# A four-layer attention and expert kernel: own keys' products before the second expert layer, linear layers as plain fp32 products

## The chip, the cores and the metric

The kernel runs on all 8 cores of one Trainium2 chip. The batch of 16 sequences is divided, two sequences of 128 tokens to a core, and every core does the same work on its own two. The cores do not talk to each other. The metric is the device time in microseconds of the slowest core. The profile is that of one execution, read on the slowest of its cores.

## The reference, cut to what matters

```python
x = x + _L0_xattn_ref(_layernorm(x), ctx, ctx, Wc, bc)     # softmax attention over ctx, then @ Wc.T + bc
x = x + _L0_ffn_ref(_layernorm(x), ...)                    # 8 experts, top 2, and a shared one
x = x + _L1_xattn_ref(_layernorm(x), ctx, ctx)             # attention over ctx, no projection
x = x + _L1_ffn_ref(_layernorm(x), ...)                    # 32 experts, top 8 of 4 groups, shared
x = x + _L2_xattn_ref(_layernorm(x), ctx, Wq, Wkv_expand, Wout)
x = x + _L2_ffn_ref(_layernorm(x), w_gate_up, w_proj)      # ternary weights, bf16 rounding
x = x + _L3_xattn_ref(_layernorm(x), ctx, ctx)
x = x + _L3_ffn_ref(_layernorm(x), ...)                    # 8 experts, top 2, shared

def _L2_xattn_ref(q, latent_kv, Wq, Wkv_expand, Wout):
    qp = q @ Wq.T
    kv = latent_kv @ Wkv_expand.T
    k, v = jnp.split(kv, 2, axis=-1)
    ...                                                    # causal softmax attention, 16 heads
    return out @ Wout.T
```

x is 16 x 128 x 256, ctx 16 x 128 x 64, all fp32. The router choices (top 2, top 8) need nearly exact logits.

## The kernel before, in words

The eight steps are called A0, F0, A1, F1, A2, F2, A3, F3: attentions (A) and feed-forward layers (F). Four linear layers stand beside them: wc (the projection after A0), wq and wkv (queries, and keys and values, of A2; wkv are the "own keys") and wout (after A2). The five engines each run one program written out by hand, tied by semaphores. SP only starts DMAs, in a fixed order; an instruction that waits holds up all that is behind it on its engine.

Precision: a reduced format (F32R) is read by TensorE in one pass. Where more is needed, a value is split into a high part (a rounded copy) and a low part (the rest), and a product is three matmuls: high by high, high by low, low by high. Expert weights are loaded by SP into WS, ScalarE writes the high part WH (`split_high`, L661), GpSimd the low part WL (`split_low`, L538), and SP may load block idx + 4 into the same WS buffer when the low part of block idx is done (L397). The expert layers' inner loop is gate and up products (L1482, L1484: 12 matmuls a step) and a down product in plain fp32 (L1523, L1525), each of whose calls stands in the trace as two matmuls.

All linear weights come with one 1 MB load into LWRAW (L411). ScalarE and GpSimd split it in two parts: `linear_high` (L665) and `linear_low` (L545). Part 0 (gate0, wc) is split during A0, part 1 (the rest, 1616 columns) while F0 begins: ScalarE before `high("F0")`, GpSimd after the normalised rows of F0 are there and ahead of the low parts of expert blocks 4 to 7. SP waits for both low parts (`lwl`) ahead of the first two loads of ternary weights (QA, L407), since QA lies where LWRAW lay; the loads of expert blocks 8 and later stand behind that wait.

Before each linear layer and each F, `turn` (L1301) transposes its input into PSUM, ScalarE copies the high part to XT (`high`, L694), VectorE writes the low part (`low_part`, L915), and TensorE multiplies (`product`, by `three`, L1273 to L1275; `router`, L1320 to L1323). Where TensorE would wait, matmuls without use keep it busy (`keep_clock`, L1280); `IDLE_TURN` gives their number at each turn. F1 and F3 turn and route their first tile while the attention before is still ending.

The own keys lie within F1 at steps 4 to 7 (`own_keys`, L1434 and L1273 to L1275 on TensorE; L767, L774, L775 on ScalarE; L1114 on VectorE): ctx is turned, split, multiplied by wkv three times per tile, and copied to VU_A2 (values) and KK (keys). From step 8 GpSimd and TensorE arrange the keys per unit. F0 and F1 also carry the ternary rounding of w_gate_up and w_proj in chunks (`quant`), at steps named in `QUANT_AT`.

Of the kernel before, what the change touches and what calls it, by code (L numbers as in the profile page):

```python
# [156 lines left out]
IDLE_TURN = {"wc": 2, "F0": 13, "F1": 9, "wq": 8, "wout": 2, "F2": 13, "F3": 9}  # L157
# [48 lines left out]
LW_PARTS = (slice(0, LIN_AT["router1"]), slice(LIN_AT["router1"], LW_C))  # L206
# [18 lines left out]
    "kx kt k2 vu kv_t kv_hi kv_lo kv_mm kv_out ku_hi ku ku_t k2own "  # L225
# [8 lines left out]
QUANT_AT = {F0: (range(3, 3 + 3 * TQ_F0, 3), 0), F1: ((7, 11, 14, 17, 20, 23, 26), TQ_F0 + TQ_A1)}  # L234
# [10 lines left out]
def build(nc, x, ctx, lw, bias_c, bias_r, bias_g, wb, qw, out):  # L245
    stack = ExitStack()
    with stack:
# [8 lines left out]
        LW = sb("LW", [P, 2, LW_C], F32R)  # L256
# [41 lines left out]
        XTC = KU[0:CD, 1].rearrange("p (h t) -> p h t", h=2)  # L298
# [17 lines left out]
        with ExitStack() as lw_stack:  # L316
            LWRAW = sb("LWRAW", [P, LW_C], F32, lw_stack)
# [16 lines left out]
        def turn_bank(name, t):  # L334
            return B[(6 if name in FFN else 0) + t]

# [17 lines left out]
        def tokens(t):  # L354
            return bass.ts(t, P)
# [24 lines left out]

        def key_index(name):
            return {"A0": 0, "A1": 1}[name]
# [5 lines left out]
        def _(sp):  # L388
# [22 lines left out]
            sp.dma_start(LWRAW[:], lw).then_inc(S.ld_lw, 16)  # L411
# [3 lines left out]
            for idx in range(RAW, NW):  # L415
# [32 lines left out]
        def _(pool):  # L448
# [162 lines left out]
            linear_low(0)  # L611
# [10 lines left out]
            linear_low(1)  # L622
# [33 lines left out]
        def _(act):  # L656
# [63 lines left out]
            def attention(a, xbase=None):  # L720
# [3 lines left out]
                for stage, n, s in ORDER[a.name]:  # L724
# [8 lines left out]
                    if stage == "R":  # L733
# [3 lines left out]
                        nc.scalar.copy(QXT2[:, n % 2], B[4 + TURNED[a.name].index(("R", n)) % 2][:]).then_inc(S.q2, 1)  # L737
                    if stage == "S":
# [11 lines left out]
                    if stage == "L":  # L750
                        linear_high(n)
# [11 lines left out]

            def own_keys(at):
                if at == 0:
                    act.wait_ge(S.kv_t, 1)
                    nc.scalar.copy(XTC[:, 0], B[6][0:CD, 0:T]).then_inc(S.kv_hi, 1)  # L767
                if at == 3:
                    a = ATT["A2"]
                    act.wait_ge(S.vu, 3)  # L770
                    for t in range(NT):
                        act.wait_ge(S.kv_mm, t + 1)
                        of_v = B[6 + t][:, D:].rearrange("p (u h d) -> p u h d", u=2, d=a.d)
                        nc.scalar.copy(VU["A2"][:, 2 * t:2 * t + 2, :, 0:a.d], of_v)  # L774
                        nc.scalar.copy(KK[:, t], B[6 + t][:, 0:D]).then_inc(S.kv_out, 1)  # L775
# [61 lines left out]
            linear_high(1)  # L837
# [5 lines left out]
            high("F1")  # L843
# [18 lines left out]
        def _(dve):  # L862
# [832 lines left out]
```

## Time and profile before

| | us |
|---|---|
| time, median of 3 runs | 319.12 (318.07 to 319.6) |
| the profiled execution's own time | 317.63 |
| its span, slowest core (core 3) | 315.9 |
| spans of its 8 cores | 313.2 to 315.9 |
| TensorE matmul busy | 297.3 (94%) |
| VectorE, ScalarE, GpSimd busy | 205.8, 160.2, 134.5 |
| chain that ended last: TensorE, VectorE, ScalarE, issue, DMA, GpSimd | 74%, 8%, 6%, 5%, 3%, 2% |

TensorE is busy nearly all the time, so the page's shares say little alone. What counts is the chain of waits: which engine's instruction each step of TensorE followed. Matmul rows give a start and a modelled duration that overlaps the next; the chain gives the distance from one to the next. The granted clock (PEclk) is 1.00 where TensorE ran at 2.4 GHz by the records and 0.50 at 1.2 GHz.

### The profile page before, as it was taken

To read this page: it belongs to the slowest core of one execution; us is meant where nothing else is said; L and a number is where in the kernel's file an instruction comes from. 1 tells how busy PE (TensorE), PEld (TensorE's weight loads), DVE (VectorE), ACT (ScalarE), POOL (GpSimd) and SP (SyncE) were. 2 spreads that over 40 slices of the span, in tenths; PEclk is the share of its full clock that TensorE was granted. 3 is DMA by queue.
4 is the path that set the end of the run, shared out by engine and by line. 5 is a ranking of instruction groups with operands and counts; after the bars stand their busy time and mean duration, and the time that the engine had idled before them with its cause. 6 is when DMAs were issued, how large, how long until landed. Compare 5 with 4: busy or idle time off the path is not lost.

```text
span 315.9 us, 6262 instructions; the slowest of 8 cores (313.2 to 315.9 us)
## 1 busy us (share of the span) xinstructions
PE 297.3 (94%) x2124; PEld 244.8 (77%) x2124; DVE 205.8 (65%) x534; ACT 160.2 (51%) x339; POOL 134.5 (43%) x219
## 2 busy tenths in 40 slices
PE   8898989999999999999999998999999999999996
PEld 5656978786555898999999995777798555689995
DVE  5636756898844573789999977664676965454233
ACT  3695543762686233666665442565365377433310
POOL 5095998891130024887756653041102221103510
PEclk9999999999999799999999999999999999999999
DMA  6661456974031016377767773000000031003201
GB/s 160 173 174 46 103 149 150 224 174 122 3 99 33 3 38 175 105 205 201 195 185 190 213 202 97 2 2 0 2 1 3 0 100 35 0 2 101 68 0 35
DMA packets 21039, 29.77 MB, mean 94 GB/s; under 512 B 2832, under 2 KB 11408, under 8 KB 20880
## 3 DMA queue, kind: packets, MB, share of 16 engines
q1 hardware_dynamic: 21008, 29.37, 34.8%
q8 instruction: 18, 0.29, 0.4%
q14 instruction: 13, 0.11, 0.1%
HBM read 29.10 MB, written 0.26 MB: 93 GB/s over the span
## 4 chain that ended last, share of the span: by engine, by line
PE 74%; DVE 8%; ACT 6%; issue 5%; DMA 3%; POOL 2%; SPq 0%; DVEq 0%; ACTq 0%; POOLq 0%
PE B L1482 16%; PE B L1523 9%; PE B L1484 8%; PE B L1280 6%; PE B L1525 5%; PE B L1392 4%; PE B L1377 4%; PE B L1368 4%; PE B L1355 3%; PE B L1427 2%; PE B L1479 2%; DVE QX L1081 2%; DMA WS<-wb 2%; PE B L1556 1%; POOL LW L545 1%
## 5 line engine op out<-in xcount | busy, mean ns | idle before, releaser
L538 POOL TENSOR_TENSOR WL<-WS,WH 128x256 fp32r<-128x256 f32 x124 | 89.4, 746 | 84.9 <-ACT WH L661 84.6
L1482 PE MATMUL B<-XT,WH 128*128 128x256 f32 x496 | 110.2, 302 | 0.0
L1482 PEld LDWEIGHTS B<-XT,WH 128*128 128x128 f32 x496 | 82.9, 192 | 2.3 <-issue 0.4
L1484 PE MATMUL B<-XT,WL 128*128 128x256 f32 x248 | 65.1, 284 | 0.0
L791 ACT ACTIVATE SIL<-B 128x256 f32<-128x256 f32 x70 | 26.9, 385 | 74.8 <-PE B L1482 71.2
L1122 DVE TENSOR_TENSOR AV<-B,SIL 128x256 f32<-128x256 f32 x70 | 29.5, 422 | 37.6 <-PE B L1482 30.1
L1484 PEld LDWEIGHTS B<-XT,WL 128*128 128x128 f32 x248 | 47.9, 193 | 1.1
L1081 DVE TENSOR_REDUCE QX<-B 128x4 fp32r<-128x512 f32 x48 | 31.5, 688 | 15.1 <-PE B L1368 14.4
L661 ACT CAST WH<-WS 128x512 fp32r<-128x512 f32 x62 | 37.7, 617 | 2.1 <-DMA WS<-wb 2.1
L1280 PE MATMUL B<-KS_A,IDENTR 128*128 128x512 f32 (+1 forms) x132 | 35.8, 392 | 0.0
L741 ACT ACTIVATE EX<-B 128x512 f32<-128x512 f32 x48 | 29.1, 607 | 12.6 <-PE B L1377 8.4
L1523 PE MATMUL B<-WD,AV 128*128 128x256 f32 x136 | 34.9, 379 | 0.5 <-DVE X L1154 0.5
L474 POOL TENSOR_TENSOR RS<-VE,HALF 128x1 f32<-128x1 f32 x16 | 9.1, 569 | 50.9 <-DVE VE L878 50.9
L1154 DVE SCALAR_TENSOR_TENSOR X<-B,WGT,X 128x256 f32<-128x256 f32 x60 | 26.0, 475 | 0.1
L1523 PEld LDWEIGHTS B<-WD,AV 128*128 128x128 f32 x136 | 23.3, 189 | 3.0 <-DVE AV L1122 0.9
L1280 PEld LDWEIGHTS B<-KS_A,IDENTR 128*128 128x128 f32 x132 | 22.4, 189 | 3.8 <-issue 0.8
L1525 PE MATMUL B<-WD,AV 128*128 128x256 f32 x88 | 21.9, 379 | 0.0
L1355 PE MATMUL B<-IDENT,QX 128*128 128x128 f32 x128 | 19.5, 276 | 1.8 <-DVE QS L1046 0.6
L1392 PE MATMUL B<-EX,VU_A 128*32 128x128 f32 x384 | 20.5, 285 | 0.7 <-ACT EX L741 0.7
L1377 PE MATMUL B<-QXT,KS_A 128*128 128x512 f32 x40 | 19.7, 492 | 1.0 <-ACT QXT L737 1.0
L1355 PEld LDWEIGHTS B<-IDENT,QX 128*128 128x128 f32 x128 | 14.8, 140 | 6.0 <-issue 2.1
L1368 PE MATMUL B<-KS_A,QXT 128*128 128x512 f32 (+1 forms) x48 | 16.5, 398 | 1.6 <-ACT QXT L730 0.6
(199 smaller groups left out, 457.9 us busy)
## 6 DMA issues: line engine op xcount, KB each, us to landing
WS<-wb SPq DMA_DIRECT2D x62, 256.0 KB, 3.2
WD<-wb SPq DMA_DIRECT2D x62, 128.0 KB, 3.3
QA<-qw SPq DMA_DIRECT2D x12, 256.0 KB, 4.3
LWRAW<-lw SPq DMA_DIRECT2D x1, 1072.0 KB, 9.7
X<-x SPq DMA_DIRECT2D x2, 128.0 KB, 2.9
out<-X SPq DMA_DIRECT2D x2, 128.0 KB, 1.8
BC<-bias_c SPq DMA_DIRECT2D x1, 128.0 KB, 10.3
CTX<-ctx SPq DMA_DIRECT2D x1, 64.0 KB, 1.9
```

Source lines behind the costliest of these rows:

```text
L538: last = nc.gpsimd.tensor_tensor(WL[:, idx % RING, cols], WS[:, idx % RAW, cols], WH[:, idx % RING, cols].bitcast(F32), ALU.subtract)
L661: nc.scalar.copy(WH[:, idx % RING], WS[:, idx % RAW]).then_inc(S.whi, 1)
L1081: nc.vector.tensor_reduce(maxima, of_step, AX, ALU.max).then_inc(S.mx, 1)
L1122: nc.vector.tensor_tensor(AV[:, n % HELD], B[2 + n % 2][:, 0:T], SIL[:, n % 3], ALU.mult).then_inc(S.mul, 1)
L1280: nc.tensor.matmul(bank[:, 0:of.shape[1]], by, of, start=True, stop=True)
L1355: last = nc.tensor.transpose(bank[:, tokens(j)], QX[:, n, tokens(j)].bitcast(F32), IDENT[:])
L1377: last = nc.tensor.matmul(B[2 + s % 2][:], KS1[a.keys][:, n, tokens(s)], QXT2[:, n % 2], start=True, stop=True)
L1392: last = nc.tensor.matmul(B[6 + n % 2][bass.ts(j, STRIP), tokens(s)], values_of, EX[:, (q0 + s) % 4, tokens(j)], start=True, stop=True, sk ...
L1482: last = nc.tensor.matmul(bank[:, 0:T], WH[:, k, at], x, start=first, stop=final)
L1484: nc.tensor.matmul(bank[:, 0:T], WL[:, k, at], x, start=False, stop=False)
L1523: last = nc.tensor.matmul(B[4 + n % 2][:, bass.ts(t, D)], hidden, WD[:, idx % RING], start=True, stop=True)
L1525: last = nc.tensor.matmul(B[6 + t][:, 0:D], hidden, WD[:, idx % RING], start=i == 0, stop=i == f.n - 1)
```

## The change

The linear weights stay unsplit in LW and are loaded there directly; LWRAW is gone and QA no longer shares its place. Only the 96 router columns, moved to the front (`LIN_N`), are split, into RW, during A0. wc, wq and wout become one plain fp32 matmul call per half of the depth, of the turned input as ScalarE copies it (XW) and of LW, and VectorE writes no low part for them. ctx is turned in A0, behind the first keys, and copied to CT. The own keys' products, two plain fp32 calls of 512 columns, stand between A1 and F1 where 8 of the 9 `keep_clock` matmuls were; ScalarE copies their results (`own_values`) between the two high parts of F1. The steps of F1's ternary chunks move.

```diff
-IDLE_TURN = {"wc": 2, "F0": 13, "F1": 9, "wq": 8, "wout": 2, "F2": 13, "F3": 9}
+IDLE_TURN = {"wc": 2, "F0": 13, "F1": 1, "wq": 8, "wout": 2, "F2": 13, "F3": 9}
...
-LIN_N = {"gate0": 8, "wc": 256, "router1": 32, "wq": 256, "wkv": 512, "wout": 256, "gate3": 8}
+LIN_N = {"gate0": 8, "router1": 32, "gate3": 8, "wc": 256, "wq": 256, "wkv": 512, "wout": 256}
-LW_PARTS = (slice(0, LIN_AT["router1"]), slice(LIN_AT["router1"], LW_C))
+ROUTER_C = LIN_AT["wc"]
...
-QUANT_AT = {F0: (range(3, 3 + 3 * TQ_F0, 3), 0), F1: ((7, 11, 14, 17, 20, 23, 26), TQ_F0 + TQ_A1)}
+QUANT_AT = {F0: (range(3, 3 + 3 * TQ_F0, 3), 0), F1: ((5, 8, 12, 15, 19, 22, 26), TQ_F0 + TQ_A1)}
...
-        LW = sb("LW", [P, 2, LW_C], F32R)
+        LW = sb("LW", [P, LW_C])
+        RW = sb("RW", [P, 2, ROUTER_C], F32R)
+        XW = sb("XW", [P, KD, T])
+        CT = sb("CT", [CD, T])
...
-        XTC = KU[0:CD, 1].rearrange("p (h t) -> p h t", h=2)
...
+        def own_bank(t):
+            return B[4 + (TURNED["A1"].index(("O", UNITS - 1)) + 1) % 2 if t else 2]
...
-            sp.dma_start(LWRAW[:], lw).then_inc(S.ld_lw, 16)
+            sp.dma_start(LW[:], lw).then_inc(S.ld_lw, 16)
...
                 if idx == RING - 1:
-                    sp.wait_ge(S.lwl, len(LW_PARTS))
                     quant_load(0)
                     quant_load(1)
...
-            def linear_low(part):
-                pool.wait_ge(S.lwh, part + 1)
-                cols = LW_PARTS[part]
-                nc.gpsimd.tensor_tensor(LW[:, 1, cols], LWRAW[:, cols], LW[:, 0, cols].bitcast(F32), ALU.subtract).then_inc(S.lwl, 1)
+            def routers_low():
+                pool.wait_ge(S.lwh, 1)
+                nc.gpsimd.tensor_tensor(RW[:, 1], LW[:, 0:ROUTER_C], RW[:, 0].bitcast(F32), ALU.subtract).then_inc(S.lwl, 1)
...
-            linear_low(0)
+            routers_low()
...
             pool.wait_ge(S.ln_xn, xn_at("F0") + NT)
-            linear_low(1)
             split_low(SPLIT_IN_A0)
...
-            def linear_high(part):
+            def routers_high():
                 act.wait_ge(S.ld_lw, 16)
-                nc.scalar.copy(LW[:, 0, LW_PARTS[part]], LWRAW[:, LW_PARTS[part]]).then_inc(S.lwh, 1)
+                nc.scalar.copy(RW[:, 0], LW[:, 0:ROUTER_C]).then_inc(S.lwh, 1)
 
...
-                    nc.scalar.copy(XT[:, 0, :, tokens(t)], turn_bank(name, t)[:, 0:D].rearrange("p (c q) -> p c q", c=KD)).then_inc(S.ln_hi, 1)
+                    nc.scalar.copy(XT[:, 0, :, tokens(t)] if name in FFN else XW[:, :, tokens(t)], turn_bank(name, t)[:, 0:D].rearrange("p (c q) -> p c q", c=KD)).then_inc(S.ln_hi, 1)
...
+                        if a.index == 0 and n == 0:
+                            act.wait_ge(S.kv_t, 1)
+                            nc.scalar.copy(CT[:], B[7][0:CD, 0:T]).then_inc(S.kv_hi, 1)
...
+            def own_values():
+                a = ATT["A2"]
+                act.wait_ge(S.vu, 3)
+                for t in range(NT):
+                    act.wait_ge(S.kv_mm, t + 1)
+                    of_v = own_bank(t)[:, D:].rearrange("p (u h d) -> p u h d", u=2, d=a.d)
+                    nc.scalar.copy(VU["A2"][:, 2 * t:2 * t + 2, :, 0:a.d], of_v)
+                    nc.scalar.copy(KK[:, t], own_bank(t)[:, 0:D]).then_inc(S.kv_out, 1)
+
             def own_keys(at):
-                if at == 0:
-                    act.wait_ge(S.kv_t, 1)
-                    nc.scalar.copy(XTC[:, 0], B[6][0:CD, 0:T]).then_inc(S.kv_hi, 1)
...
-            linear_high(1)
...
-            high("F1")
+            high("F1", 0)
+            own_values()
+            high("F1", 1)
...
-            def own_keys():
-                dve.wait_ge(S.kv_hi, 1)
-                nc.vector.tensor_tensor(XTC[:, 1], B[6][0:CD, 0:T], XTC[:, 0].bitcast(F32), ALU.subtract).then_inc(S.kv_lo, 1)
...
-            turn("wc")
-            low_part("wq", 0)
-            low_part("wq", 1)
-            turn("wout")
...
-            def three(res, l_hi, l_lo, r_hi, r_lo, first=True, last=True):
-                nc.tensor.matmul(res, l_hi, r_hi, start=first, stop=False)
-                nc.tensor.matmul(res, l_hi, r_lo, start=False, stop=False)
-                return nc.tensor.matmul(res, l_lo, r_hi, start=False, stop=last)
+            def own_products():
+
+                pe.wait_ge(S.kv_hi, 1)
+                w = bass.ds(LIN_AT["wkv"], LIN_N["wkv"])
+                for t in range(NT):
+                    if t:
+                        pe.wait_ge(S.o, ATT["A1"].unit + UNITS - 1)
+                    nc.tensor.matmul(own_bank(t)[:], CT[:, tokens(t)], LW[0:CD, w], start=True, stop=True).then_inc(S.kv_mm, 1)
...
+                        if name == "F1":
+                            own_products()
                         keep_clock(IDLE_TURN[name], B[1], IDENTR[:], KS1["A1"][:, 0])
...
-                pe.wait_ge(S.lwl, 1 if name == "wc" else len(LW_PARTS))
+                pe.wait_ge(S.ld_lw, 16)
                 n = LIN_N[name]
                 for t in tiles or range(NT):
-                    pe.wait_ge(S.ln_lo, turn_at(name) + t + 1)
+                    pe.wait_ge(S.ln_hi, turn_at(name) + t + 1)
                     res = B[2 + t][:, 0:n]
                     for c in range(KD):
                         w = bass.ds(LIN_AT[name] + c * n, n)
-                        last = three(res, XT[:, 0, c, tokens(t)], XT[:, 1, c, tokens(t)], LW[:, 0, w], LW[:, 1, w],
-                                     c == 0, c == KD - 1)
+                        last = nc.tensor.matmul(res, XW[:, c, tokens(t)], LW[:, w], start=c == 0, stop=c == KD - 1)
                     last.then_inc(S.ln_mm, 1)
...
-                if at == 0:
-                    for t in range(NT):
-                        last = nc.tensor.transpose(B[6][0:CD, tokens(t)], CTX[:, t], IDENT[:])
-                    last.then_inc(S.kv_t, 1)
-                if at == 2:
-                    pe.wait_ge(S.kv_lo, 1)
-                    w = bass.ds(LIN_AT["wkv"], LIN_N["wkv"])
-                    for t in range(NT):
-                        three(B[6 + t][:], XTC[:, 0, tokens(t)], XTC[:, 1, tokens(t)], LW[0:CD, 0, w],
-                              LW[0:CD, 1, w]).then_inc(S.kv_mm, 1)
...
+                            if i == 0 and f is F1:
+                                pe.wait_ge(S.kv_out, NT)
...
             keys("A0", B[0])
+            for t in range(NT):
+                last = nc.tensor.transpose(B[7][0:CD, tokens(t)], CTX[:, t], IDENT[:])
+            last.then_inc(S.kv_t, 1)
             keep_clock(IDLE_KEYS, B[1], XT[:, 0, 0, 0:P], of_ones)
```

TensorE where A1 goes over into F1, before. B6 is the bank of F1's first turned tile, B3 the router's:

```order
L1280 MATMUL B1<-KS1_A1,IDENTR 128x512 [waits o]
L1280 MATMUL B1<-KS1_A1,IDENTR 128x512 x2
L1427 MATMUL B5<-IDENT,OT 128x128 [waits ot]
L1427 MATMUL B5<-IDENT,OT 128x128 x3
L1301 MATMUL B6<-IDENT,XN 128x128 [waits ln_xn]
L1301 MATMUL B6<-IDENT,XN 128x128
L1280 MATMUL B1<-KS1_A1,IDENTR 128x512 x9
L1320 MATMUL B3<-LW,XT 128x32 [waits ln_hi,lwl]
L1323 MATMUL B3<-LW,XT 128x32
L1320 MATMUL B3<-LW,XT 128x32
```

And after:

```order
L1279 MATMUL B1<-KS1_A1,IDENTR 128x512 [waits o]
L1279 MATMUL B1<-KS1_A1,IDENTR 128x512 x2
L1428 MATMUL B5<-IDENT,OT 128x128 [waits ot]
L1428 MATMUL B5<-IDENT,OT 128x128 x3
L1300 MATMUL B6<-IDENT,XN 128x128 [waits ln_xn]
L1300 MATMUL B6<-IDENT,XN 128x128
L1274 MATMUL B2<-LW,CT 128x512 [waits kv_hi]
L1274 MATMUL B4<-LW,CT 128x512 [waits o]
L1279 MATMUL B1<-KS1_A1,IDENTR 128x512
L1320 MATMUL B3<-RW,XT 128x32 [waits ln_hi,lwl]
L1323 MATMUL B3<-RW,XT 128x32
```

Two calls of 512 columns (own keys, tile 0 to bank 2 and tile 1 to bank 4) stand where eight fillers stood; the second waits for a result of A1 to be read.

GpSimd from the roots of F0's first normalisation, before. WL is the low part of an expert block:

```order
L562 MEMSET WTS 128x256
L563 MEMSET WTS 128x2x2 [waits const]
L474 TENSOR_TENSOR RS<-VE,HALF 128x1 [waits ve] x2
L545 TENSOR_TENSOR LW<-LWRAW,LW 128x1616 [waits lwh,ln_xn]
L538 TENSOR_TENSOR WL<-WS,WH 128x256 [waits whi]
L538 TENSOR_TENSOR WL<-WS,WH 128x256
```

And after:

```order
L566 MEMSET WTS 128x256
L567 MEMSET WTS 128x2x2 [waits const]
L479 TENSOR_TENSOR RS<-VE,HALF 128x1 [waits ve] x2
L543 TENSOR_TENSOR WL<-WS,WH 128x256 [waits whi,ln_xn]
L543 TENSOR_TENSOR WL<-WS,WH 128x256
L590 MEMSET GROUP 128x128
```

The low part of 1616 columns of linear weights no longer stands ahead of that of block 4.

ScalarE at the same place as the first piece, before. XT is the high part of F1's turned tile:

```order
L741 ACTIVATE EX<-B3 128x512 [waits pv,st]
L746 COPY OT<-B7 128x512 [waits tb,pv]
L694 CAST XT<-B6 128x2x128 [waits ln_t]
L694 CAST XT<-B7 128x2x128 [waits ln_t]
L762 ACTIVATE RT0<-B3 128x64 [waits ln_mm]
```

And after:

```order
L752 COPY OT<-B7 128x512 [waits tb,pv]
L697 CAST XT<-B6 128x2x128 [waits ln_t]
L776 COPY VU_A2<-B2 128x16x16 [waits kv_mm,vu]
L777 COPY KK<-B2 128x256
L776 COPY VU_A2<-B4 128x16x16 [waits kv_mm]
L777 COPY KK<-B4 128x256
L697 CAST XT<-B7 128x2x128 [waits ln_t]
L768 ACTIVATE RT0<-B3 128x64 [waits ln_mm]
```

Four copies, which wait for the own keys' products, now stand ahead of the high part of F1's second tile.

## Rows read from the trace of the kernel before

**Rows 1.** The page, first section: busy time, share of span, instructions of TensorE.
```profile
PE 297.3 (94%) x2124; PEld 244.8 (77%) x2124; DVE 205.8 (65%) x534; ACT 160.2 (51%) x339; POOL 134.5 (43%) x219
```
**Rows 2.** Cores: span, mean granted clock of TensorE.
```profile
core 3: 315.9 us, clock 0.995
...
core 5: 314.6 us, clock 0.995
```
**Rows 3.** Stretches of core 3: length, busy by PE, PEld, DVE, ACT, POOL; PEclk, DMA, GB/s.
```profile
106.60:110.20 3.60, 3.60 (x19) 3.60 (x19) 1.50 (x6) 1.89 (x3) 0.00 (x0) 0.53 0.02 7
108.00:195.00 87.00, 85.82 (x579) 79.07 (x578) 70.00 (x174) 42.30 (x93) 51.61 (x80) 0.99 0.61 164
```
**Rows 4.** Timeline, wc: start, duration, engine, instruction.
```profile
26.45 0.36 PE L1273 MATMUL B<-LW,XT 128*128 128x256 f32 x1 [0.17 <-DVE XT L915]
...
27.44 0.43 DVE L924 TENSOR_TENSOR X<-B,X 128x256 f32<-128x256 f32 x1 [0.28 <-PE B L1275]
...
28.66 0.42 DVE L924 TENSOR_TENSOR X<-B,X 128x256 f32<-128x256 f32 x1
```
**Rows 5.** Chain of waits where F0 begins: start, time, what.
```profile
31.20 3.71 POOL LW L545
...
36.35 5.07 DMA WS<-wb
```
**Rows 6.** Timeline within F0, TensorE, VectorE and GpSimd.
```profile
42.05 5.93 POOL L538 TENSOR_TENSOR WL<-WS,WH 128x256 fp32r<-128x256 f32 x8
42.74 0.38 PE L1343 MATMUL B<-QU,GROUP 128*128 128x512 bf16 x1 [0.47 <-ACT QU L715]
46.57 0.83 DVE L1053 TENSOR_TENSOR QM<-QD,QU 128x512 bf16<-128x512 bf16 x1
47.79 0.39 PE L1499 MATMUL B<-WT,SEL 128*128 128x256 f32 x1 [1.05 <-DVE AV L1129]
...
58.30 0.95 POOL L494 MEMSET KS<- 128x1024 f32 x1
58.67 0.42 DVE L1053 TENSOR_TENSOR QM<-QD,QU 128x512 bf16<-128x512 bf16 x1
```
**Rows 7.** Timeline, SP's queue before block 8's load.
```profile
34.95 0.80 SPq L407 DMA_DIRECT2D QA<-qw  x2
```
**Rows 8.** Chain of waits within F1, down products and own keys.
```profile
117.33 0.86 PE B L1523 x4
...
119.84 0.86 PE B L1523 x4
...
122.13 0.86 PE B L1523 x4
...
126.18 0.86 PE B L1523 x4
```
**Rows 9.** Timeline where A1 goes over into F1.
```profile
102.07 2.35 PE L1280 MATMUL B<-KS_A,IDENTR 128*128 128x512 f32 x9
...
105.04 0.44 PE L1301 MATMUL B<-IDENT,XN 128*128 128x128 f32 x2
105.52 0.37 ACT L694 CAST XT<-B 128x256 fp32r<-128x256 f32 x1 [2.79 <-PE B L1301]
```
**Rows 10.** Timeline in A0, ScalarE before its first exponential.
```profile
13.28 0.60 ACT L741 ACTIVATE EX<-B 128x512 f32<-128x512 f32 x1 [0.60 <-PE B L1377]
```
**Rows 11.** Chain of waits at wq.
```profile
195.67 0.94 PE B L1280 x4
...
196.68 0.36 PE B L1273
```
**Rows 12.** Chain of waits at wout.
```profile
222.49 0.43 DVE XT L915
...
223.06 0.36 PE B L1273
...
224.71 3.03 PE B L1280 x13
```

More of the change, by code:

```diff
@@ L315, in build @@
         sb("UNUSED", [P, 10 * BANK - (9 + HELD) * T])
-        with ExitStack() as lw_stack:
-            LWRAW = sb("LWRAW", [P, LW_C], F32, lw_stack)
         QA = sb("QA", [P, 2, TQ_C])
@@ L335, in turn_bank, with low_at @@
             return B[(6 if name in FFN else 0) + t]
+        def low_at(name):
+            return NT * [n for n in TURNS if n in FFN].index(name)
         def xn_at(name):
@@ L750, in attention @@
                     if stage == "L":
-                        linear_high(n)
+                        routers_high()
             def exponentials(f):
@@ L762, in exponentials @@
                     nc.scalar.activation((RT if f is F1 else R8)[0][:], of_all, ACT.Exp, scale=-1.0).then_inc(S.ep, 1)
-            def own_keys(at):
-                if at == 0:
-                    act.wait_ge(S.kv_t, 1)
-                    nc.scalar.copy(XTC[:, 0], B[6][0:CD, 0:T]).then_inc(S.kv_hi, 1)
-                if at == 3:
-                    a = ATT["A2"]
-                    act.wait_ge(S.vu, 3)
-                    for t in range(NT):
[L772 to L775, printed above, removed]
+            def own_values():
[6 more added lines that the diff above has]
+                    nc.scalar.copy(KK[:, t], own_bank(t)[:, 0:D]).then_inc(S.kv_out, 1)
+            def own_keys(at):
                 if at + KEYS2_AT - 4 in KEYS2_UNITS:
@@ L1311, in router @@
                 n, at = LIN_N[ROUTER[name]], LIN_AT[ROUTER[name]]
-                if name == "F1":
-                    pe.wait_ge(S.lwl, len(LW_PARTS))
+                pe.wait_ge(S.lwl, 1)
                 for t in tiles:
@@ L1316, in router @@
                     for part in range(2):
-                        pe.wait_ge((S.ln_hi, S.ln_lo)[part], turn_at(name) + t + 1)
+                        pe.wait_ge((S.ln_hi, S.ln_lo)[part], (turn_at, low_at)[part](name) + t + 1)
                         for c in range(KD):
                             x, w = XT[:, part, c, tokens(t)], bass.ds(at + c * n, n)
-                            last = nc.tensor.matmul(res, x, LW[:, 0, w], start=part == t == c == 0,
+                            last = nc.tensor.matmul(res, x, RW[:, 0, w], start=part == t == c == 0,
                                                     stop=part == 1 and c == KD - 1, skip_group_check=True)
                             if part == 0:
-                                nc.tensor.matmul(res, x, LW[:, 1, w], start=False, stop=False, skip_group_check=True)
+                                nc.tensor.matmul(res, x, RW[:, 1, w], start=False, stop=False, skip_group_check=True)
                 if t == NT - 1:
@@ L1387, in values @@
                     pe.wait_ge(S.ex, q0 + s + 1)
+                    if a.index == 0 and n == 1 and s == 0:
+                        pe.wait_ge(S.kv_hi, 1)
                     if s == 0 and n >= 2:
@@ L1430, in own_keys @@
             def own_keys(at):
-                if at == 0:
-                    for t in range(NT):
-                        last = nc.tensor.transpose(B[6][0:CD, tokens(t)], CTX[:, t], IDENT[:])
-                    last.then_inc(S.kv_t, 1)
-                if at == 2:
-                    pe.wait_ge(S.kv_lo, 1)
-                    w = bass.ds(LIN_AT["wkv"], LIN_N["wkv"])
-                    for t in range(NT):
-                        three(B[6 + t][:], XTC[:, 0, tokens(t)], XTC[:, 1, tokens(t)], LW[0:CD, 0, w],
-                              LW[0:CD, 1, w]).then_inc(S.kv_mm, 1)
                 if at + KEYS2_AT - 3 in KEYS2_UNITS:
@@ L1473, in gate_up @@
                             if i == 0 and side == 0:
-                                pe.wait_ge((S.ln_hi, S.ln_lo)[part], turn_at(name) + NT)
+                                pe.wait_ge((S.ln_hi, S.ln_lo)[part], (turn_at, low_at)[part](name) + NT)
                             for c in range(KD):
```

3 lines of the change are left out of this document (removed), and 1 row of the table SEMAPHORES.

## The prediction

> **What bounds the kernel now.** I read the page first: TensorE is busy 94% of the span [rows 1], so time is won where TensorE has less to do or waits less. Then the cores: core 3, the slowest, has a mean clock of 0.995, and so has core 5, which is 1.3 us shorter [rows 2]. Then the stretches: on core 3 the granted clock is 0.53 in the 3.6 us where F1 begins, nearly all of it at 1.2 GHz instead of 2.4, so such a piece costs about 3.6 x 0.47 = 1.7 us, since TensorE is busy all through it [rows 3]. In F1 (108 to 195 us) TensorE is busy 85.8 of 87 us [rows 3]: whatever is taken out of TensorE's list there comes off the time. Last the chain of waits and the timelines at each place that the change touches. Two pieces of that chain are not TensorE's: GpSimd's low part of the linear weights at 31.20 for 3.71 us, and behind it a weight load of 5.07 us from 36.35 [rows 5].
>
> **The change part by part.**
>
> *Own keys out of F1.* The down products, four matmuls of 0.86 us together, come at a distance of 2.29 us in an ordinary step (119.84 to 122.13). With the two transposes of ctx it is 2.51 (117.33 to 119.84), with the six split products 4.05 (122.13 to 126.18) [rows 8]. The excess is 0.22 + 1.76 = 1.98 us of TensorE's list, and nothing new takes its place: the same seven ternary chunks are summed, at other steps. I take 1.98, from 1.7 (if the moved chunks make a step wait once) to 2.0.
>
> *Own keys between A1 and F1.* A call of 256 plain fp32 columns is two matmuls and takes 0.43 us (four for two calls in 0.86 [rows 8]). No row has 512 columns in plain fp32. By columns a call takes 0.86 and both 1.72 (an estimate from that row); eight fillers of 512 columns are 8 x 0.233 = 1.86 (13 in 3.03 [rows 12]). From below, had 64 rows of depth halved the cost, 0.86; from above, at four times a filler's 0.233, 1.87. So the stretch is between 1.0 shorter and 0.01 longer, I take 0.14 shorter, and the sum takes 0: the nine fillers run from 102.07 to about 104.2, the router's first tile follows, and the second tile is turned only at 105.04, when VectorE and GpSimd have normalised it [rows 9]. Queued behind the products on TensorE are one filler, the router and that turn. On ScalarE four copies stand ahead of the high part of the second tile. That one begins at 105.52 after 2.79 us of idleness and takes 0.37 [rows 9]. Four such copies are 1.5 us; the second product ends near 104.0, its two copies near 104.8, so 0.7 us are left. Without that cover each further us of the products goes on the time.
>
> *Context turned in A0.* Two transposes more ahead of three fillers on TensorE, covered by the wait for ScalarE's keys, and one ScalarE copy of 64x256 ahead of the first exponential, which waits 0.60 us for TensorE anyway [rows 10]; a copy of 256 columns takes 0.37 [rows 9]. Cost 0; at most 0.4 were both covers gone.
>
> *Linear weights unsplit, at the start of F0.* GpSimd's 3.71 us for 1616 columns at 31.20 go; 96 columns are split in A0 instead (0.2 us by columns). So block 4's low part starts 3.7 us earlier, and so does SP's load of block 8, which before stood behind that low part and behind the two QA loads issued at 34.95 [rows 5, 7]. In the new order these two are issued during A0, behind the loads of blocks 4 to 7. The load of block 8 then goes out near 32.3 (31.20 - 0.3 + 1.4 for block 4's low part) and lands by 37.4 even if it took the same 5.07 us, 4.0 us earlier than the 41.4 of before. What was late behind it: TensorE waited 0.47 us for ScalarE's QU at 42.74, and that goes. What is late next is the 1.05 us wait at 47.79, for VectorE's weighed block [rows 6]. It stands behind two ternary steps on VectorE, of which L1053 took 0.83 at 46.57 while GpSimd was in its run of eight low parts (42.05 to 47.98), but 0.42 at 58.67 while GpSimd only cleared memory [rows 6]. After the change that run is over before, and GpSimd is mostly at masks then. So both steps may be up to 0.41 shorter. I take 0.47 + 0.5 = about 1.0, from 0.3 (the wait at 47.79 stays and part of the first comes back as another) to 1.5 (both gone).
> The Trainium skill says the same of the two engines ("SBUF — State Buffer", section "Who interferes with whom"): a VectorE instruction with two inputs from SBUF contends with a GpSimd instruction that reads SBUF, but not with one that only writes. The two L1053 rows bear it out. By that rule a mask step of GpSimd that reads still costs VectorE something: 0.47 + 0.3 would be won here, where clearing alone would give 0.47 + 0.8.
>
> *wc.* TensorE waits 0.17 us for the low part, and the six split products take from 26.45 to VectorE's start at 27.44, 0.97 with the fill; two plain calls are 0.86. So VectorE starts 0.17 + 0.11 = 0.28 earlier. The second tile's addition begins at 28.66, as soon as VectorE is through with the first (27.44 + 1.22) [rows 4], and its product is ready by then either way. I take 0.27, from 0 to 0.3.
>
> *wq.* Fillers run from 195.67 to 196.61 and the product starts at 196.68 [rows 11], so the low part that goes had almost covered itself. The first product ends 0.16 earlier, the second costs 0.86 instead of 0.71. Sum 0, from 0.2 shorter to 0.3 longer.
>
> *wout.* The product starts one low part (0.43, with its issue 0.46) earlier, at 222.60, and both tiles take 0.24 + 4 x 0.43 = 1.96 instead of 1.65 (223.06 to 224.71). Behind them TensorE runs 13 fillers without a wait, 3.03 us [rows 12], so only the end of the products counts: 0.15 shorter, from 0.3 longer (were the start not earlier) to 0.3 shorter.
>
> *Sum.* 1.98 + 1.0 + 0.27 + 0 + 0.15 = 3.4 us, bounds 1.7 + 0.3 + 0 - 0.3 - 0.3 = 1.4 and 2.0 + 1.5 + 0.3 + 0.2 + 0.3 = 4.3. The span of 315.9 becomes 312.5 and the profiled execution's 317.63, which has 1.73 around the span, 314.2. That execution is 1.5 below the median of the runs, 319.12, and below all three. Against the median the sum gives 315.7. Other cores gain less in F0 where a half-clock piece had already covered the wait (core 5), and the slowest of eight then decides, so I forecast 315.9.
>
> **The rivals.**
>
> *The freed wait comes back in F0.* VectorE's chain of ternary and weighing steps is still the limit in F0, and removing the late load only lets TensorE reach it sooner: for it speaks that the longer wait, 1.05 us, is for VectorE and not for the load [rows 6]; against it, that its steps were slow beside GpSimd's run. The 1.0 of F0 shrinks to 0.1, the gain to 2.5: 316.6.
>
> *A second half-clock piece on the slowest core.* Cores 3 and 5 each have one [rows 2]; where it falls differs by core. F1 now begins earlier against F0, so one core may get both. For it: TensorE is thinly used at both entries (2.79 us between two high parts on ScalarE [rows 9]). Against: no core has two now. It gives 3.4 - 1.7 = 1.7 us, so 317.4.
>
> *Plain fp32 of 64 rows holds the clock less well than the fillers.* This is the slower case. The eight fillers that go stood right ahead of the thin stretch that already cost core 3 its clock. If the new products count for less, TensorE falls to 1.2 GHz while they run: 1.72 becomes 3.44, the cover of about 1 us is used up, and the first F1 steps run at half as well; wq and wout, now plain fp32 too, would each bring a piece of 1.7. With 0.7 + 1.7 + 1.7 + 1.7 = 5.8 lost against 3.4, the time is 321.5. It decides from two such pieces on. Against it: the down products are plain fp32 and take 0.86 of the 2.29 us of every step of F1 [rows 8], at a clock of 0.99 that has the piece at its start in it [rows 3].
>
> *The change doesn't do what it says at F0.* If the early QA loads held up the loads of blocks 4 to 7, ScalarE would wait for these between A0 and F0 instead. The QA pair is issued behind all of them, so I give this no more than a share of the first rival.
>
> **How the numbers follow.** My forecast 0.55; the first rival 0.22, 316.6; the second piece 0.17, 317.4; the slower case 0.04, 321.5; the rest 0.02. About 0.5%, or 1.6 us, is what a measurement can tell here from no change; that line is at 317.5. Forecast and first rival lie below it almost whole (0.76), the second piece by about a third (0.06): faster 0.82. Within: 0.14. Slower: 0.04. The range: from 315.9 down by the bound of the sum (0.9) and by a run in which the slowest core has no half-clock piece (part of 1.7) to 314.0; up to the second piece with the scatter of the runs, 317.9. The three runs before spread over 1.5 us.
>
> **What would show it.** The chain within F1 should have no L1434 and no six products, every down product at 2.29 or 2.51 from the last. GpSimd's first low part of F0 should begin near 31 and SP's load of block 8 near 32.3, and L1343 should wait for nothing. L1053 near 46 should be nearer 0.42 than 0.83, the wait of L1499 there under 0.9. The two own products should take 1.7 us and the second high part of F1 start right behind its turn, near 104 after the shift. VectorE's addition of wc should start near 27.2 and wout's fillers 0.15 earlier relative to the table load ahead. The prediction is wrong if TensorE waits as long in F0 as before, if ScalarE's copies hold up the second tile, or if a core shows a clock below 0.99.

## The result and the profile after

The changed kernel takes 316.67 us (median of 9 runs, 315.59 to 318.75 and one of 333.71), the kernel before, run beside it on the same chip, 318.86 (9 runs, 317.53 to 319.6). In some executions, whatever the kernel, the cores of one die or both show a lower clock and the time is longer (as in the 333.71 here, and in 7 of 12 runs of one experiment below); ratios and the counts of runs below leave these out. The ratio is 0.9941, 95% interval 0.992 to 0.9962, so 1.2 to 2.6 us are gained. The forecast was 315.9, in a range of 314.0 to 317.9. The profiled execution of the changed kernel took 315.59 us, 1.69 of it around the span of 313.9; that of before took 317.63.

First the page's line of busy times, then the cores, then two stretches of core 5 (length, busy time by engine, granted clock, DMA share, GB/s), all of the changed kernel. They answer to [rows 1 to 3].

```profile
PE 294.1 (94%) x2102; PEld 242.1 (77%) x2102; DVE 203.9 (65%) x527; ACT 158.9 (51%) x338; POOL 129.6 (41%) x218
...
core 5: 313.9 us, clock 0.995
...
106.00:109.60 3.60, 3.50 (x19) 3.53 (x20) 1.39 (x4) 1.89 (x3) 0.00 (x0) 0.61 0.00 0
108.00:195.00 87.00, 85.58 (x580) 79.47 (x580) 71.95 (x177) 42.35 (x90) 52.19 (x81) 0.99 0.65 164
```

The half-clock piece where F1 begins is still there, now on all eight cores; before, two of eight had it in the profiled execution. For F0, here is the timeline of core 5 of the changed kernel (start, duration, engine, line, operation, and idle time ahead with what ended it):

```profile
32.82 0.33 SPq L403 DMA_DIRECT2D WS<-wb  x1
...
36.89 1.68 POOL L561 CAST SEL<-WHOSE 128x1792 fp32r<-128x1792 f32 x1
...
36.96 1.64 DVE L985 TENSOR_TENSOR R<-R,R 128x16 f32<-128x16 f32 x1
38.63 0.66 DVE L992 CAST WTS<-R 128x16 fp32r<-128x16 f32 x1
39.33 0.65 DVE L993 TENSOR_TENSOR WTS<-R,WTS 128x16 fp32r<-128x16 f32 x1
39.90 0.74 DVE L1123 TENSOR_TENSOR AV<-B,SIL 128x256 f32<-128x256 f32 x2
...
40.36 0.39 PE L1475 MATMUL B<-XT,WH 128*128 128x256 f32 x1 [1.26 <-DVE AV L1123]
...
46.93 0.43 DVE L1058 TENSOR_TENSOR QM<-QD,QU 128x512 bf16<-128x512 bf16 x1
...
47.75 0.39 PE L1492 MATMUL B<-WT,SEL 128*128 128x256 f32 x1 [0.20 <-DVE AV L1130]
```

Block 8's load goes out at 32.82 instead of 36.35, and the ternary step that had taken 0.83 takes 0.43 [rows 5, 6]; the wait ahead of the weighed block is 0.20 instead of 1.05. All that was forecast. But there is a new wait of 1.26 us at 40.36. VectorE's small product of routing weights (L985, 128x16) starts 0.07 us after GpSimd's cast of SEL (the table that spreads routing weights over units) and ends at 38.60, as that cast does (38.57). In the kernel before (core 3) the cast ran 3.5 us later, and the same instruction took 0.18:

```profile
36.80 0.18 DVE L980 TENSOR_TENSOR R<-R,R 128x16 f32<-128x16 f32 x1
...
40.41 1.68 POOL L557 CAST SEL<-WHOSE 128x1792 fp32r<-128x1792 f32 x1
```

The change took 3.7 us out of GpSimd's list ahead of the cast and so brought it forward on to VectorE's routing. The Trainium skill says why the small one does not just run slower but stands still ("SBUF — State Buffer", section "Summary: rules for kernel authors"): where VectorE reads two inputs from SBUF and GpSimd reads SBUF too, the second of the two instructions is blocked until the first is through. The trace agrees: the two end together on all eight cores. And in a later run (the changed kernel with fillers, core 6), where the product starts 0.41 behind the cast, it takes that much less and ends with it again:

```profile
37.14 1.68 POOL L561 CAST SEL<-WHOSE 128x1792 fp32r<-128x1792 f32 x1
...
37.55 1.30 DVE L985 TENSOR_TENSOR R<-R,R 128x16 f32<-128x16 f32 x1
```

At the entry of F1 (timeline of core 5, changed kernel):

```profile
102.28 1.98 PE L1274 MATMUL B<-LW,CT 64*128 64x512 f32 x4
...
104.19 0.50 PE L1279 MATMUL B<-KS_A,IDENTR 128*128 128x512 f32 x1
...
104.56 0.38 ACT L777 COPY KK<-B 128x256 f32<-128x256 f32 x1
...
105.11 0.43 PE L1300 MATMUL B<-IDENT,XN 128*128 128x128 f32 x2
...
105.58 0.37 ACT L697 CAST XT<-B 128x256 fp32r<-128x256 f32 x1 [0.64 <-PE B L1300]
...
106.10 0.25 PE L1320 MATMUL B<-RW,XT 128*128 128x32 f32 x1 [0.56 <-ACT XT L697]
```

The two products take 1.91 us to the next instruction instead of 1.72; ScalarE's last copy is through at 104.94, and its high part waits for the turn, not for the copies [rows 9]. In F1 the down products stand 2.29 us apart, or 2.49 where a ternary chunk's matmuls lie between, where 4.05 us had been [rows 8]:

```profile
119.49 1.03 PE L1516 MATMUL B<-WD,AV 128*128 128x256 f32 x4
121.78 1.02 PE L1516 MATMUL B<-WD,AV 128*128 128x256 f32 x4
124.27 1.03 PE L1516 MATMUL B<-WD,AV 128*128 128x256 f32 x4
126.56 1.03 PE L1516 MATMUL B<-WD,AV 128*128 128x256 f32 x4
```

**Lengths of stretches.** The spans of eight cores mix what a change does with where half-clock pieces fall. So I cut each core's TensorE timeline at five instructions: the first gate product of F0, the first turn of queries of A1, the first gate product of F1, the turn of the first tile of wq, the first gate product of F3. On core 5 of the changed kernel these are:

```profile
32.97 0.37 PE L1475 MATMUL B<-XT,WH 128*128 128x256 f32 x1
...
74.53 0.63 PE L1354 MATMUL B<-IDENT,QX 128*128 128x128 f32 x4 [0.26 <-DVE QX L1042]
...
106.76 0.56 PE L1475 MATMUL B<-XT,WH 128*128 128x256 f32 x1
...
193.15 0.44 PE L1300 MATMUL B<-IDENT,XN 128*128 128x128 f32 x2 [0.89 <-DVE XN L887]
...
275.99 0.36 PE L1475 MATMUL B<-XT,WH 128*128 128x256 f32 x1
```

so F0 is 74.53 - 32.97 = 41.56. The three stretches between A1 and F3 are then the same to 0.15 us on all cores, unless a piece of half clock lies in them. All in us, from the profiled executions; "clean" is without a piece in the stretch:

| | F0 | A1 to F1 | F1 | wq to F3 |
|---|---|---|---|---|
| before, clean | 40.45, 41.08, 41.07, 41.74, 41.75, 41.75 | 32.17 to 32.20 | 87.03 | 83.14 to 83.21 |
| before, with a piece | 41.78, 41.76 | | 88.53 | |
| after | 41.54 to 41.60, clean | 32.19 to 32.34 | 86.29 to 86.40, all with a piece | 82.81 to 82.94 |

A piece in F1 costs 1.50 us (88.53 - 87.03). What one in F0 of the kernel before costs can't be read: the two cores with it lie at the top of six clean ones that spread over 1.3 us. In the mean of eight cores F0 is 41.42 before and 41.58 after, so nothing of the 1.0 us that was forecast there is left.

### The profile page after: what moved, and what is told of

Same layout as the page of the kernel before. It is cut to its first block, busy times and chain, and to the rows that moved or that the text cites. A ratio compares the mean times of both kernels' runs of the same rounds, so it can differ in the third digit from the quotient of the medians.

```text
span 313.9 us, 6213 instructions; the slowest of 8 cores (313.1 to 313.9 us)
## 1 busy us (share of the span) xinstructions
PE 294.1 (94%) x2102; PEld 242.1 (77%) x2102; DVE 203.9 (65%) x527; ACT 158.9 (51%) x338; POOL 129.6 (41%) x218
## 4 chain that ended last, share of the span: by engine, by line
PE 78%; DVE 8%; ACT 6%; issue 5%; DMA 1%; POOL 1%; SPq 0%; DVEq 0%; ACTq 0%; POOLq 0%
PE B L1475 18%; PE B L1516 9%; PE B L1477 9%; PE B L1518 5%; PE B L1279 5%; PE B L1393 4%; PE B L1376 4%; PE B L1367 4%; PE B L1354 3%; PE B L1428 2%; PE B L1472 2%; DVE QX L1086 2%; PE B L1335 1%; DMA X<-x 1%; PE B L1492 1%
## 5 line engine op out<-in xcount | busy, mean ns | idle before, releaser
L1279 PE MATMUL B<-KS_A,IDENTR 128*128 128x512 f32 (+1 forms) x124 | 34.6, 397 | 0.0
L1279 PEld LDWEIGHTS B<-KS_A,IDENTR 128*128 128x128 f32 x124 | 21.2, 189 | 4.3 <-issue 1.6
```

Of the source, the lines that this page charges most:

```text
L1279: nc.tensor.matmul(bank[:, 0:of.shape[1]], by, of, start=True, stop=True)
```

## The experiments

**SEL out of F0.** The masks are built ahead of A0's first low part, the cast stands in the wc stage, where GpSimd had been idle.

```
             values("A0")
+            whose_units()          # masks only
             for idx in range(SPLIT_IN_A0):
...
             shared_weights(0)
+            spread_units()         # the cast of SEL
...
             split_low(SPLIT_IN_A0 + 1)
-            whose_units()
```

> The changed kernel, with GpSimd's list for SEL taken apart: the masks (WHOSE) are built before the first low part of A0, and the cast of 128x1792 stands behind the clearing of WTS in the wc stage, instead of between the low parts of blocks 5 and 6 in F0. Theory A (the cast ran into VectorE's routing arithmetic at 36.89 and made TensorE wait 1.26 us at 40.36 in the changed kernel): L985 falls from 1.64 us to about 0.2, the wait at the third block falls under 0.4, and the time is 0.9 to 1.3 us less, 315.5, ratio to the kernel before 0.990. Rival B (the wait is for VectorE's list as a whole and comes back elsewhere in F0): L985 is short, but the waits in F0 add up to the same, 316.7, ratio 0.994.

315.33 us (4 runs, 315.08 to 315.7), ratio to before 0.9899 [0.9854, 0.9943]. The cast and the small product on core 4:

```profile
25.79 1.68 POOL L562 CAST SEL<-WHOSE 128x1792 fp32r<-128x1792 f32 x1
...
37.26 0.21 DVE L987 TENSOR_TENSOR R<-R,R 128x16 f32<-128x16 f32 x1
```

And TensorE's waits in F0 there (30 to 74 us; engine, what it waits for, us in total, times, longest):

```profile
PE B L1302 <- DVE XN L889: 0.8, 2, 0.6
PE B L1494 <- DVE AV L1132: 0.7, 3, 0.3
PE B L1477 <- ACT QU L720: 0.3, 1, 0.3
PE B L1551 <- DVE AV L1132: 0.3, 1, 0.3
```

The 1.26 us wait at the third block is gone, and nothing came in its place. F0 is 40.50 to 40.52 on the clean cores, against 41.60 after: 1.1 us. Theory A holds, rival B falls.

SEL's new place also takes nearly 4 us more out of GpSimd's list in F0 (the masks and the cast), which could be worth something by itself. So here is the next down product behind the collision, in the changed kernel (core 5, where F0 begins at 32.97) and then here (core 1, with F0's begin):

```profile
41.18 1.02 PE L1518 MATMUL B<-WD,AV 128*128 128x256 f32 x4
```

```profile
32.36 0.37 PE L1477 MATMUL B<-XT,WH 128*128 128x256 f32 x1
...
39.51 1.02 PE L1520 MATMUL B<-WD,AV 128*128 128x256 f32 x4
```

It comes 8.21 us after F0's begin there (8.21 to 8.23 on all eight cores) and 7.15 here (7.13 to 7.15 on the clean four). So 1.07 of the 1.10 is there within one block of the collision, and next to nothing is left for the rest of F0.

**Own keys back in F1.** `own_products()` and the copies at the third and fourth of the own keys' old steps in F1, nine fillers, the old steps of the ternary chunks. ctx stays turned in A0.

> The changed kernel with the two plain fp32 products of the own keys, and their four copies, back in F1 (third and fourth step), the nine fillers back ahead of the router, and the ternary chunks at their old steps. Theory A (the move out of F1 took its full price off TensorE's list, and the stretch ahead of F1 had room): one step of F1 is longer by the 1.7 to 2.0 us of the products, time 318.5, ratio 0.999. Rival C (the products hold TensorE's clock less well than the fillers, so all cores pay a half-clock piece at the entry of F1 and get it back here): fewer cores show that piece, and the time is only 0.3 to 0.8 more than the changed kernel, 317.2, ratio 0.9955.

318.26 us (10 runs), ratio 0.9978 [0.9954, 1.0002]. F1 is 86.98 to 87.00 on clean cores. Against the 84.89 that F1 has clean with the changed order (in the runs below) that is 2.10. Three of eight cores show a piece at F1's entry, and the mean clock over its runs is 0.9943, against 0.9935 for the changed kernel and 0.9936 for before. So rival C gives less than 0.1% in clock, and theory A's price stands.

**GpSimd late again.** Three subtractions that nobody reads, 3.95 us in all, ahead of the low part of block 4.

```
+            for k, c in ((0, 512), (1, 512), (0, 496)):
+                const(nc.gpsimd.tensor_tensor(WL[:, SPLIT_IN_WC + k, 0:c], LW[:, 0:c], LW[:, 512:512 + c], ALU.subtract))
             split_low(SPLIT_IN_A0)
```

> The changed kernel with GpSimd given back 1520 columns of subtraction (three pieces, about 3.6 us) at the start of F0, ahead of the low part of block 4; nothing reads the result. It undoes the F0 term alone. As the prediction had it, this costs 1.0 us: 317.7, ratio 0.997. As the trace of the changed kernel reads (the late load's waits go, but the new wait of 1.26 us at the third block takes most of it back), it costs 0.2, with the wait at the third block gone and the two old waits back: 316.9, ratio 0.9947.

316.1 us (8 runs, 315.77 to 316.38), ratio 0.9917 [0.9893, 0.994]. Neither: with 3.95 us of useless work the kernel is not slower than without. F0 is 40.84 to 40.91 clean, 0.7 shorter than the changed kernel's. The collision is gone (the cast is late again, at 40.51 on core 1, and the small product takes 0.17), and of the old waits most did not come back.

**The QA loads held too.** The same, and SP issues the two QA loads only behind that work, as before the change (`sp.wait_ge(S.lwl, 2)`).

> The changed kernel with the 3.6 us of GpSimd work back at the start of F0, as in the run before, and besides SP's two QA loads held until that work is through, as the kernel before had it. With both, the start of F0 is undone whole. Theory D (what made TensorE wait in the kernel before was the load of block 8 behind the QA pair, not GpSimd's late low parts): ScalarE waits about 2 us for the block again, TensorE about 0.5 us for QU, and cores of one clock need 0.5 us more than with the GpSimd work alone, 313.3 (ratio 0.993). Rival E (the QA pair does not matter): no wait for the block at ScalarE, 312.8 (ratio 0.9917).

Its 10 runs (median 318.05, ratio 0.996 [0.9923, 0.9996]) scatter from 315.62 to 319.64, too widely to tell the theories apart, so I read the stretches: F0 is 41.47 to 41.52 on five of the seven cores without a piece there (the others have 41.80 and 42.16, the latter with a wait of 1.0 us for ScalarE's WT). ScalarE's wait for block 8's load, first in the run before (core 1), then in this one (core 0):

```profile
ACT WH L666 <- DMA WS<-wb: 0.7, 1, 0.7
```

```profile
ACT WH L669 <- DMA WS<-wb: 2.1, 1, 2.1
```

Theory D holds in ScalarE's wait and in the length of F0. TensorE's own wait for QU is only 0.2 us there, not the 0.5 that was expected; how the 0.65 reaches TensorE I did not trace. So F0 can be put together: 40.5 with all early and no collision; 0.36 more with GpSimd late and SEL back in F0 (40.86); 0.65 more with the QA pair ahead of block 8's load (41.5). The prediction's 1.0 us for F0 is there as a sum, 0.36 + 0.65, and the collision takes back 1.1 (41.60 - 40.50).

**SEL early in the kernel before.**

> The kernel before, with SEL's masks built ahead of the low parts in A0 and its cast in the wc stage, as in the first experiment. There the cast ran from 40.41, when VectorE had nothing to do. Theory A (the price of the cast is the collision that the change made, by bringing it 3.5 us forward): little to win here, 0 to 0.3 us, ratio 0.999 to 1.000. Rival F (the cast costs wherever it stands in F0, as it holds up the low parts behind it): 0.8 us or more, ratio below 0.9975.

Ratio 0.9978 [0.9937, 1.0019], from only 5 runs. That interval holds both expectations. F0 lies between 40.79 and 41.56 on the six cores of the profiled run that kept their clock, 41.32 in the mean, against 41.42 and 41.64 in two traces of the kernel before. So 0.1 to 0.3 us, as theory A has it, with a spread over the cores that is larger; SEL early is worth less here than the 1.1 us of F0 in the changed kernel.

**Own keys twice.**

```
+                    nc.tensor.matmul(own_bank(t)[:], CT[:, tokens(t)], LW[0:CD, w], start=True, stop=True)
                     nc.tensor.matmul(own_bank(t)[:], CT[:, tokens(t)], LW[0:CD, w], start=True, stop=True).then_inc(S.kv_mm, 1)
```

> The changed kernel with each of the own keys' products done twice over between A1 and F1. It asks whether the products are covered there. If 0.7 us of cover is left, as predicted, the second 1.98 us costs 1.3; as the trace of the changed kernel reads (the router ends at 105.1, the second tile is normalised at 105.02, so TensorE has nothing left there), it costs 1.9 us: cores of one clock 314.9, ratio 0.999. If it costs under 0.7, the products had much more cover than that.

Ratio 0.9986 [0.9932, 1.0039]. The stretch from A1 to F1 is 33.91 to 33.94 on six cores, 1.70 more than 32.22. On core 7 the products stand from 101.75 to 105.38:

```profile
101.75 1.12 PE L1274 MATMUL B<-LW,CT 64*128 64x512 f32 x2
...
105.38 0.50 PE L1280 MATMUL B<-KS_A,IDENTR 128*128 128x512 f32 x1
```

Of the 3.63 us one pair is 1.91, so 1.72 are new, and 1.70 of them show. The place was full: TensorE had no cover left, where the prediction counted 0.7. The second pair takes 1.72, where the expectation had 1.9.

**The kernel before, for its clocks.**

> The kernel before, unchanged, to read the clock and the span of each core in several executions. If the new products hold the clock less well than the fillers, the cores of this kernel show a mean clock of 1.0 clearly more often than those of the changed one (about 17 of 64 cores there by its records), and most of its cores have no half-clock piece. If the pieces fall by chance, the shares are alike. Time: ratio 1.000.

Ratio 0.9991 [0.9963, 1.0018]. Of 80 cores in 10 runs 10 are at 1.0, 55 at about 0.995, 4 at 0.989, 11 at 0.984 or lower; of the changed kernel's 64, 8, 36, 19 and 1. The mean clock is 0.9936 and 0.9935. The change moves the pieces about, and does not make them more. They start at three places, about 33, 106 and 276 us: the entries of F0, F1 and F3.

**Fillers in the gaps of these entries.** On top of SEL early: three more fillers ahead of F0's first turn, two behind the second tile's turn of F1 and F3.

```
-IDLE_TURN = {"wc": 2, "F0": 13, ...
+IDLE_TURN = {"wc": 2, "F0": 16, ...
...
+                    elif t and name in FIRST_TILE_EARLY:
+                        keep_clock(2, B[1], IDENTR[:], KS1["A1"][:, 0])
```

> The kernel of the first experiment (SEL early) with fillers in the gaps in which TensorE waits at the entries of F0, F1 and F3: three more of 256 columns ahead of F0's first turn, and two of 512 behind the second tile's turn of F1 and F3. Theory G (the half-clock pieces at 32, 106 and 276 us come from the thin stretches at these entries): fewer cores with such pieces, mean clock of all cores above 0.997 against 0.993, time 314.0, ratio 0.985. Rival H (the pieces do not depend on these gaps): shares as before, the fillers cost 0 to 0.5 us, 315.5, ratio 0.990.

313.52 us (4 runs, 313.38 to 313.59), ratio 0.9838 [0.9821, 0.9855]. Mean clock 0.9985. Here are the fillers at F1's entry of core 5, where TensorE had waited 0.56 us:

```profile
104.94 0.71 PE L1281 MATMUL B<-KS_A,IDENTR 128*128 128x512 f32 x2
105.74 0.25 PE L1324 MATMUL B<-RW,XT 128*128 128x32 f32 x1
```

No core has a piece at F1 or F3 any more, three have one at F0. Theory G holds.

**The same fillers alone, in either kernel.**

> The kernel before with the fillers of the last run in the gaps at the entries of F0, F1 and F3, and nothing else. Theory G (they keep the half-clock pieces away whatever the kernel): mean clock of the cores from 0.993 to about 0.998, time 1.5 to 2.2 us less, ratio 0.994. If it is theory H after all, and the last run owed its gain to something of the changed kernel, the ratio is 0.999 to 1.001.

> The changed kernel with the same fillers and SEL left where the change puts it. Together with the run on the kernel before it gives the price of the change with few half-clock pieces in either: cores of one clock say 2.2 us, so the ratio is 0.987 (0.994 less 0.007). If SEL's early place is worth its 0.9 here too, this run is 0.9 us slower than the kernel with both, 314.4. If the F0 term of the prediction (1.0 us) was only hidden by the clock, the two runs differ by 3.0 us or more.

316.82 us (4 runs, 316.43 to 317.05; ratio 0.9922 [0.99, 0.9945]) and 313.94 (4 runs, 313.86 to 314.1; ratio 0.9837 [0.982, 0.9854]). The kernel before gains 2.5 us by its ratio; the changed one 2.7 against its own median in the first runs. With the pieces mostly gone the change is worth 2.88 us, 316.82 - 313.94, and this splits up by stretches (mean of eight cores, us):

| | to F0 | F0 | A1 to F1 | F1 | wq to F3 | F3 to the end | span |
|---|---|---|---|---|---|---|---|
| before, fillers | 32.96 | 41.50 | 32.18 | 87.03 | 83.14 | 37.63 | 314.44 |
| after, fillers | 32.55 | 41.59 | 32.22 | 84.89 | 82.84 | 37.72 | 311.81 |
| difference | -0.41 | +0.09 | +0.04 | -2.14 | -0.30 | +0.09 | -2.63 |

The slowest core gains a little more than the mean: F0 was 40.48 to 42.31 us long before, by core, and is 41.57 to 41.61 after. The expected 0.9 for SEL early shows only by half in the medians here (313.94 against 313.52), since three of that kernel's cores still paid a piece in F0 (41.5 for 40.5); the changed kernel's longer F0 hides it.

**More fillers at F0's entry.** 17 for 16, and 4 for 2 behind the first turn.

> The kernel with SEL early and the fillers, with three fillers of 256 columns more at the entry of F0 (17 for 16 ahead of the first turn, 4 for 2 behind it), where 3 of 8 cores still showed a half-clock piece. If that piece comes from the thin stretch there, no core has it, and the slowest core is at 1.0: 312.7, ratio 0.981. The three take 0.43 us against waits of 0.41, so if the piece stays the time is 313.5 to 313.7.

312.86 us (three runs, 312.71 to 312.94), ratio 0.9802 [0.9782, 0.9822]. No core has a piece in F0, F1 or F3:

```profile
core 0: 311.0 us, clock 0.999
core 1: 311.2 us, clock 1.000
```

F0 is 40.46 to 40.52 on all eight. This version beats both kernels: 312.86 against 319.12 of the kernel before beside it, a ratio of 0.9802 where the changed kernel has 0.9941.

## Why the prediction was right or wrong

**Own keys out of F1: held, a little more.** 1.98 forecast, 2.14 measured, and 2.10 when put back. Of the 0.16 above the forecast 0.11 are in the seven ternary chunks: a step with one was 0.22 to 0.23 us longer than an ordinary one before, and is 0.20 longer for five of them now. The rest I did not trace.

**Own keys between A1 and F1: held, its working not.** +0.04 for a forecast 0. But two sizes were off: the products take 1.91, not 1.72, above the upper bound of 1.87, and the cover of 0.7 us was ScalarE's alone. TensorE's own list was full, as the doubled products show. A cover has to be read for each engine of the chain, and the smallest counts.

**Context in A0: held.** ScalarE's copy to CT fits into its wait: what is left ahead of the first exponential is 0.33 us, where it was 0.60 [rows 10], and the exponential follows TensorE's matmul as before. Core 5 of the changed kernel:

```profile
13.09 0.37 ACT L743 COPY CT<-B 64x256 f32<-64x256 f32 x1
13.78 0.60 ACT L747 ACTIVATE EX<-B 128x512 f32<-128x512 f32 x1 [0.33 <-PE B L1376]
```

**F0: this step failed.** 1.0 forecast as gained; measured in the mean of the cores is 0.09 lost with the fillers and 0.16 without, and 0.15 to 0.7 gained on the slowest cores only. Both parts of the term came (the load early, the ternary steps fast), and undoing them costs 1.0 by the experiments. What the step left out is what else stands in GpSimd's list behind the 3.71 us. The prediction moved the low parts and the load forward, and named the masks as what GpSimd would be doing at 46; it did not follow the cast of SEL, which moved too, to 36.9. The rule that it quoted spoke against this change at just that place. Its first rival gave the F0 term 0.1, and was right in the amount, by luck: the mechanism was another, not the limit of VectorE's ternary chain but a GpSimd instruction brought forward on to its routing.

**wc: held in its sum, by luck in its terms.** From ScalarE's copy of the first tile to VectorE's addition it is 1.71 us now and was 1.96: 0.25 for 0.27. First core 3 of the kernel before, then core 5 of the changed one:

```profile
25.48 0.37 ACT L694 CAST XT<-B 128x256 fp32r<-128x256 f32 x1 [0.75 <-PE B L1301]
```

```profile
25.91 0.37 ACT L697 COPY XW<-B 128x256 f32<-128x256 f32 x1 [0.75 <-PE B L1300]
...
27.62 0.42 DVE L929 TENSOR_TENSOR X<-B,X 128x256 f32<-128x256 f32 x1 [1.40 <-PE B L1335]
```

The product starts 0.64 behind the copy (26.55 on that core) instead of 0.97 (26.45), so 0.33 are won there, not 0.17. From its start to the addition it takes 1.07, where it took 0.99: 0.08 are lost, where the prediction had 0.11 won. It had set 0.97 us of six split products, with the fill, against 0.86 of two plain calls without it.

The start of F0 comes 0.41 earlier in the pair with fillers, 0.18 in the first pair; the spread over the cores, 0.5 to 1, hides the rest.

**wq and wout: right in sign, wout twice the size.** From the turn of wout's second tile to the 13 fillers it was 2.56 (core 3), and is 2.23 (core 5 of the changed kernel):

```profile
221.98 0.44 PE L1301 MATMUL B<-IDENT,AO 128*128 128x128 f32 x2
...
224.54 1.32 PE L1280 MATMUL B<-KS_A,IDENTR 128*128 128x512 f32 x5
```

```profile
219.93 0.44 PE L1300 MATMUL B<-IDENT,AO 128*128 128x128 f32 x2
220.55 1.97 PE L1335 MATMUL B<-LW,XW 128*128 128x256 f32 x8 [0.18 <-ACT XW L697]
...
222.16 3.39 PE L1279 MATMUL B<-KS_A,IDENTR 128*128 128x512 f32 x13
```

The product starts 0.46 earlier, as forecast; eight plain matmuls take 1.61 to the next instruction, not 1.96, since a call of 256 columns here comes every 0.40, and twelve split ones took 1.48, not 1.65. That makes 0.33 for 0.15. wq gave nothing, as forecast.

**The sum and the clock.** 3.4 forecast; 2.63 in the mean span and 2.88 in the median where the pieces are mostly out; 2.2 in the plain pair, with an interval of 1.2 to 2.6, so where the pieces fall hides part of the gain. That the time still lies within 0.8 us of the forecast is in part luck: F0 is off by 1.1, while F1, wout and the stretch ahead of F0 gave 0.16, 0.18 and 0.14 more than forecast, and the range was wide enough to hold the first two rivals. Two of the three signs that the prediction named for its being wrong came: TensorE waits as long in F0 as before (2.8 us by the sum of its waits on core 5, against 2.7 on core 3 before), and cores show a clock below 0.99. The second rival came true: in 7 of 8 runs the slowest core has two pieces or more (clock 0.988 or 0.989 in six, 0.983 in one). But the kernel before is no better: in 14 of 21 runs of the first experiments its slowest core is at 0.984. That the prediction saw no core with two pieces was one execution of many. The slower rival, plain fp32 of 64 rows, fell: the mean clock is the same within 0.1%.

## What to carry to other kernels

When work is taken out of an engine's list, follow everything behind it, to the first long instruction that reads SBUF, and look what the neighbour does at the new time: here one cast of 1.68 us cost as much as the whole edit had won at that place. Compare stretches between fixed instructions, core by core, before you compare medians of the slowest of eight. And try fillers even in a TensorE gap of half a microsecond, where small matmuls and short waits alternate: inside waits that were there anyway they were worth here as much as the large edit.

## What the runs showed of the hardware

Useless GpSimd work of 3.95 us made the kernel no slower. A 128x16 instruction of VectorE took 0.18 us alone, 1.64 beside a GpSimd cast of 1.68 us that began 0.07 us earlier, and 1.30 where the cast had begun 0.41 earlier. A half-clock piece can follow a short wait too: after 0.56 us on TensorE at F1's entry, among matmuls of 32 columns, it came on all eight cores of the changed kernel's trace, but only on two of eight, and in a second trace on five of eight, before, with the same wait of 0.55 or 0.56 us. With the wait filled it is gone on all cores of four kernels' profiled executions. It costs 1.50 us in F1 and in F3 (39.15 against 37.65 from F3 to the end), 1.0 in F0 with SEL early, and nothing in F0 of the changed kernel (41.58 with it, 41.59 without), where TensorE then waits that much less for VectorE. A plain fp32 call with 64 rows of depth and 512 columns takes 0.95 us, more than the 0.80 to 0.86 that two calls of 256 columns take with 128 rows.
